# New orders for the two lanes of a hand-woven transformer kernel

## The chip, the cores and the metric

The kernel runs on one core of a Trainium2 chip. The metric is device time in microseconds for one execution, the median of several runs. TensorE (PE in the rows; PEld is its weight load), VectorE (DVE), ScalarE (ACT), GpSimd (POOL) and SyncE (SP, which issues most DMAs) each run their own instruction stream and meet at semaphores. TensorE's clock has two levels here, 1.2 and 2.4 GHz; the profile gives the granted clock as a share of the higher one, so a stretch at 0.50 ran at the lower level throughout.

## The reference

Four layers, each an attention part and a feed-forward part with a residual, are applied to x of 4 batches x 512 tokens x 256 channels, with a context of the same shape. Cut to its frame:

```python
x = x + L0_xattn(layernorm(x), ctx)   # 16 heads, local window 128 + 16 global tokens, rope
x = x + L0_ffn(layernorm(x))          # light ffn + 256 routed tokens; 4 x 12 coordinate-descent steps over each row
x = x + L1_xattn(layernorm(x), ctx)   # band of +-20 keys
x = x + L1_ffn(layernorm(x))          # 4 experts of 8, top 2, and a depthwise convolution
x = x + L2_xattn(layernorm(x), ctx)   # linear attention on "focused", top-11-of-16 sparse features
x = x + L2_ffn(layernorm(x))          # 8 experts, top 2, and a shared expert
x = x + L3_xattn(layernorm(x), ctx)   # causal attention, cross attention, small ffn, three layernorms
x = x + L3_ffn(layernorm(x))          # gated ffn of 768 with integer weights
```

Batches don't depend on each other; within a batch the eight parts follow one another.

## The kernel before

The work on one batch is cut in two halves. FIRST is layers L0 and L1 (146 named chunks), SECOND is layers L2 and L3 (93 chunks). There are four stages. Stage 0 runs FIRST of batch 0 alone. Stages 1 and 2 weave FIRST of batch 1 (2) with SECOND of batch 0 (1). Stage 3 weaves FIRST and then SECOND of batch 3, which are one lane there, with SECOND of batch 2. In each stage a string of "f" and "s" says from which lane the next chunk comes: WEAVE in stages 1 and 2, END in stage 3 (lines 142 to 149). `order_of` turns a string into a list of chunks, and `interleaved` runs every engine's own part of each chunk in that list's order. So the strings set the order of the instructions in all five streams at once, and nothing else; each stream is in order, so an instruction that waits holds up all behind it on its engine.

The chunks that matter below, in their order in FIRST: `n0` to `vg` (norm, projections), `u0` to `u39` (36 units of windowed attention and a drain; scores, mask and maximum on DVE, exponential on ACT, transposes and products on PE), `wo`, `n1` to `xt1` (norms, keys and values of later layers), `c0` to `c47` with `l` and `e` between them (the coordinate-descent chain: a DVE row sum and a one-column matmul per step, with the matmuls of the dense ffn of layer L0 let in behind each step), `rank` to `n3a` (top-256 selection, norm, band attention `s1 p1 o1`, norm), `xt3` to `d3` (L1's experts).

In SECOND: `n4 n4a xt4 qp` (norm, queries), `qf1` to `qf12` (the focus: ACT log and exp, then on DVE 64 MAX8 and 64 MATCH_REPLACE8 cut into `qf4` to `qf11`), `qt y yt o4` (linear attention), `n5` to `r5` (norm, router), `g8 u8 y80 y81` (shared expert), `r5b s5 s5b s5c` (routing, scatter of rows by POOL, loads back by SP), `t0` to `t16` (15 expert tiles in a pipeline of three steps), `gather g9 u9 y90 y91 joined`, `n6` to `v60`, `a0` to `a5` and `b0` to `b5` (the two attentions of L3), `n6b nt h6 f6 n6c n6d n7 n7a xt7` (norms and small ffn), `m0` to `m5` and `y70 y71` (the last ffn).

One more thing hangs on END. The chunks of SECOND of batch 3 that come after the last "s" are taken to run alone, and where a normalised tile is waited for in one of them, `normed_T` (line 570) puts filler matmuls of 512 bf16 columns on TensorE ahead of the transposes, by `keep_clock` (line 568):

```python
ALONE = set(SECOND[-(len(END) - len(END.rstrip("f"))):])
...
                def fillers(chunk, n):
                    return n if chunk in alone else 0
...
                normed_T(b, 7, h_, normed + 6, banks, fillers("xt7", 46))
```

Of the kernel before, what the change touches and what calls it, by code (L numbers as in the profile page):

```python
# [119 lines left out]
for n_ in range(STEPS):  # L120
    CHAIN.append(f"c{n_}")
    if n_ % ITERS == ITERS - 1 and n_ < STEPS - 1:
# [16 lines left out]
SECOND += ["n6", "v61", "n6a", "xt6", "kq0", "kq1", "v60"] + [f"a{t}" for t in range(NT + 2)] + ["at", "q61"]  # L139
SECOND += [f"b{t}" for t in range(NT + 2)] + ["n6b", "nt", "h6", "f6", "n6c", "n6d", "n7", "n7a", "xt7"]  # L140
SECOND += [f"m{m}" for m in range(6)] + ["y70", "y71"]
WEAVE = ("sfsfffsffsffsfffsffsfsfsfffsfsffsfffsfsffsfsfsffsfsffsfsfsfsfsssfssfssffsfffffssfssfsfsfsfsfsffsffsf"
         "sfsffffsffsfffssffsssfffffsfsfsffsfssffsfsfsffsfffssffffsfsfssffsfsffffffsfffsffsfffsfsfsfffsfffffsf"
         "fsfsfffsffsffssfssffsfsffsffsfssfffsffs")

END = ("ffffsffsfffsffsssfffffffsfsffsfffsfffsfffffffffffffffffffffsfffffffsfsffssfffssffffsffffsfffffsfffff"
       "ffsfffsffsffffffffffssfffffffffffffsffssfsffsffffsffffffffsssfsfsffffffsfsffffffffffffsfsffsfsffsffs"
       "ffsfsfssssfffsfsfssfsffssfsfsfffffsfssfsfsssfsfffsfsffsffsffsffsffsfsfsfffsfsffffsfffsssffffffsffsfs"
       "fffffffsffssfsfsffffffsffffffsff")
assert WEAVE.count("f") == len(FIRST) and WEAVE.count("s") == len(SECOND)  # L150
assert END.count("f") == len(FIRST) + len(SECOND) and END.count("s") == len(SECOND)


def order_of(stage):

    names = (iter(FIRST + SECOND if stage == NB - 1 else FIRST), iter(SECOND))
    weave = "f" * len(FIRST) if stage == 0 else END if stage == NB - 1 else WEAVE
    return [("fs".index(c), next(names["fs".index(c)])) for c in weave]

ALONE = set(SECOND[-(len(END) - len(END.rstrip("f"))):])

# [2363 lines left out]
```

How the kernel before makes its waits and increments, by code:

```python
        def got(eng, key):  # L513
            eng.wait_ge(psum_filled[PLACE[key][0]], PLACE[key][1] + 1)
            return psb(key)
# [1 line left out]
        def in_sbuf(eng, key):  # L518
            eng.wait_ge(psum_taken[PLACE[key][0]], PLACE[key][1] + 1)
# [1 line left out]
        def wait_piece1(eng, b, i):  # L522
            n = len(PIECES1) * b + i
            eng.wait_ge(chunk1_loaded[n % NSLOT1], 16 * (n // NSLOT1 + 1))
# [1 line left out]
        def wait_piece2(eng, b, i):  # L527
            if lane_of(b) == 0:
                wait_piece1(eng, NB, i)
                return
            n = len(PIECES2) * b + i
            eng.wait_ge(chunk2_loaded[n % NSLOT2], 16 * (n // NSLOT2 + 1))
# [12 lines left out]
            def room(key, at):  # L546
                assert key not in PLACE, key
                PLACE[key] = (at, placed[at])
                if placed[at]:
                    pe.wait_ge(psum_taken[at], placed[at])
                placed[at] += 1
                return psb(key)
# [1 line left out]
            def full(ins, key):  # L555
                ins.then_inc(psum_filled[bank(key)], 1)
# [13 lines left out]
            def normed_T(b, s, half, n, banks, idle=0):  # L570
                o = [room((b, f"xT{s}", h), next(banks)) for h in range(2)]
                keep_clock(o[0], idle)
                for t in range(NT):
                    pe.wait_ge(xn_ready[half], NT * n + t + 1)
                    for h in range(2):
                        ins = T.transpose(o[h][:, tok(t)], xn[half][:, t, h * P:(h + 1) * P], ident)
                        if t == NT - 1:
                            full(ins, (b, f"xT{s}", h))
```

## Time and profile before

| | us |
|---|---|
| three runs | 1731.65, 1739.76, 1730.31 |
| median | 1731.65 |
| profiled execution, its own time | 1741.05 |
| its span (first to last instruction) | 1739.3 |
| TensorE busy | 1567.2 |
| VectorE busy | 1102.3 |
| ScalarE busy | 516.1 |
| mean granted clock of TensorE | 0.911 |

The profiled execution took 9.4 us longer than the median. A busy TensorE is not one at its peak: at the lower clock the same matmul fills twice the time. So its busy time has to be read beside the granted clock of the same stretch.

### The profile page before, as it was taken

The page shows a single profiled execution, that of the slowest core. Times are in us where ns is not written, and L with a number is a line of the kernel's source. Part 1 is how long each engine was busy: PE and PEld are TensorE (multiplying, and loading weights), DVE is VectorE, ACT ScalarE, POOL GpSimd, SP SyncE. Part 2 cuts the span into 40 slices and gives each one's busy share as a digit, 9 for nine tenths or more (in the row PEclk, how much of TensorE's full clock was granted, in tenths as well). Part 3 has the DMA queues.
Part 4 walks back from the last instruction along what each step waited for, and adds up shares of the span by engine and source line. Part 5 has one row for each costly group of instructions (what it writes and reads, how often), then busy time and mean ns, then how long its engine had stood idle before and what let it go on. Part 6 is the DMA issues. An engine that isn't in the chain of part 4 may idle for free.

```text
span 1739.3 us, 25240 instructions
## 1 busy us (share of the span) xinstructions
PE 1567.2 (90%) x8336; PEld 1045.5 (60%) x8336; DVE 1102.3 (63%) x4708; ACT 516.1 (30%) x1130; POOL 217.8 (13%) x339
## 2 busy tenths in 40 slices
PE   7998998889999799889999889889998988998869
PEld 3565554558866556456866656445666675785535
DVE  4665767765557865775556885655777666436552
ACT  2325113323443212223343220322342231232220
POOL 2001002020120211002120110100102002203010
PEclk9999999679999899798999989855898999999989
DMA  8000111035520102005531102100006252562100
GB/s 362 2 35 23 48 52 49 1 118 173 177 80 31 49 28 91 25 22 186 194 110 55 49 28 81 47 1 1 25 19 224 73 163 74 203 213 88 37 19 24
DMA packets 42465, 142.54 MB, mean 82 GB/s; under 512 B 4833, under 2 KB 20193, under 8 KB 39905
## 3 DMA queue, kind: packets, MB, share of 16 engines
q1 hardware_dynamic: 39264, 132.53, 22.5%
q0 software_dynamic: 3072, 8.39, 1.4%
q8 instruction: 69, 1.13, 0.3%
q14 instruction: 60, 0.48, 0.1%
HBM read 123.74 MB, written 17.17 MB: 81 GB/s over the span
## 4 chain that ended last, share of the span: by engine, by line
PE 69%; DVE 17%; ACT 5%; issue 3%; DMA 3%; POOL 2%; SPq 0%; DVEq 0%; ACTq 0%; POOLq 0%
PE ps L562 40%; PE ps L650 4%; PE ps L716 3%; PE ps L665 2%; PE ps L739 2%; PE ps L863 2%; PE ps L699 2%; ACT one L1569 2%; PE ps L577 2%; PE ps L568 2%; DVE small L1784 2%; PE ps L935 1%; DVE ps L1952 1%; PE ps L646 1%; DVE two L1893 1%
## 5 line engine op out<-in xcount | busy, mean ns | idle before, releaser
L562 PE MATMUL ps<-xnT,ring 128*128 128x512 f32 x544 | 257.5, 623 | 5.0 <-DVE xnT L1778 2.6
L562 PEld LDWEIGHTS ps<-xnT,ring 128*128 128x128 f32 x544 | 106.0, 200 | 128.1 <-issue 121.7
L1569 ACT ACTIVATE one<-ps,small 128x288 f32<-128x288 f32 (+2 forms) x256 | 104.7, 458 | 242.0 <-DVE small L1952 242.0
L1952 DVE CUSTOM_DVE_ANT_0 ps<-ps,constb 128x288 f32<-128x288 f32 (+2 forms) x256 | 99.6, 431 | 58.1 <-PE ps L650 44.9
L562 PE MATMUL ps<-ring,two 128*128 128x256 f32 x516 | 130.9, 398 | 2.3 <-DVE two L2350 1.3
L562 PE MATMUL ps<-two,ring 128*128 128x128 f32 (+1 forms) x768 | 117.1, 307 | 9.1 <-DVE two L2284 5.3
L1977 DVE COPY one<-ps 128x512 f32<-128x512 f32 (+1 forms) x144 | 85.8, 596 | 49.9 <-PE ps L665 45.2
L863 PEld LDWEIGHTS ps<-small,onesk 128*128 128x128 f32 x384 | 65.4, 194 | 84.3 <-DVE small L2033 59.7
L1367 POOL TENSOR_SCALAR small<-small 128x4 f32<-128x4 f32 x44 | 13.1, 298 | 815.6 <-DVE small L1787 815.6
L562 PEld LDWEIGHTS ps<-two,ring 128*128 128x128 f32 x768 | 97.4, 199 | 24.0 <-issue 23.7
L650 PE MATMUL ps<-one 32*128 32x288 f32 (+1 forms) x384 | 80.5, 501 | 34.6 <-ACT one L1569 24.9
L562 PEld LDWEIGHTS ps<-ring,two 128*128 128x128 f32 x516 | 98.2, 200 | 21.6 <-issue 6.8
L665 PE MATMUL ps<-const,one 128*128 128x128 f32 x448 | 95.3, 341 | 0.5 <-ACT one L1569 0.5
L1827 DVE TENSOR_TENSOR x<-x,ps 128x512 f32<-128x512 f32 x56 | 38.1, 684 | 74.3 <-PE ps L562 74.1
L1502 ACT ACTIVATE two<-ps 128x256 f32<-128x256 f32 (+1 forms) x126 | 54.0, 443 | 99.3 <-PE ps L562 31.6
L739 PE MATMUL ps<-ring,one 128*128 128x256 f32 x256 | 82.1, 414 | 0.0
L665 PEld LDWEIGHTS ps<-const,one 128*128 128x128 f32 x448 | 59.1, 168 | 36.3 <-issue 33.7
L863 PE MATMUL ps<-small,onesk 128*128 128x1 f32 x384 | 64.5, 237 | 17.7 <-DVE small L2033 16.8
L650 PEld LDWEIGHTS ps<-one 32*128 32x128 f32 x384 | 36.9, 229 | 63.8 <-ACT one L1569 30.3
L577 PE MATMUL ps<-const,xn 128*128 128x128 f32 x224 | 39.4, 329 | 38.0 <-DVE xn L1795 38.0
L716 PE MATMUL ps<-one,ring 128*128 128x512 f32 x128 | 72.9, 665 | 0.0
L562 PE MATMUL ps<-ring,one 128*128 128x256 f32 x300 | 71.0, 386 | 1.4 <-ACT one L1502 0.8
(356 smaller groups left out, 2950.4 us busy)
## 6 DMA issues: line engine op xcount, KB each, us to landing
ring<-in_experts SPq DMA_DIRECT2D x60, 768.0 KB, 4.5
ring<-in_first SPq DMA_DIRECT2D x16, 1024.0 KB, 4.8
ring<-in_first SPq DMA_DIRECT2D x12, 768.0 KB, 4.5
ring<-in_wint SPq DMA_DIRECT2D x12, 768.0 KB, 4.2
ring<-in_second SPq DMA_DIRECT2D x8, 768.0 KB, 4.6
two<-slots_in SPq DMA_DIRECT2D x9, 640.0 KB, 6.0
slots_out<-two SPq DMA_DIRECT2D x45, 128.0 KB, 4.3
ring<-in_second SPq DMA_DIRECT2D x8, 512.0 KB, 4.2
```

What stands on the lines that cost most here:

```text
L562: ins = T.matmul(out_, lhs(k), rhs(k), start=start and k == ks[0], stop=stop and k == ks[-1])
L577: ins = T.transpose(o[h][:, tok(t)], xn[half][:, t, h * P:(h + 1) * P], ident)
L650: full(T.matmul(o[:, 0:WIN[qt]], q, Kf[r, g, WSTART[qt]:WSTART[qt] + WIN[qt]], start=True, stop=True), keys[j])
L665: ins = T.transpose(o[:, tok(j * len(blocks) + c)], probs[:, slot_of(u), j, start:start + P], ident)
L716: ins = T.matmul(o, heavy(m)[0][:, k, :], xhT[:, k, :], start=(k == 0), stop=(k == 1))
L739: ins = T.matmul(ot, hH[:, m, tok(t)], heavy(m)[1], start=False, stop=(m == 7))
L863: ins = T.matmul(chain[:, n:n + 1], onesk[:, :], rs[:, n % 2:n % 2 + 1], start=True, stop=True)
L1502: taken(A(dst, o if src is None else src(o), ACT.Copy), key)
L1569: taken(A(probs[:, slot_of(u), j, 0:WIN[qt]], psb((b, "S", u, j))[:, 0:WIN[qt]], ACT.Exp, bias=nm[:, u % 2, j:j + 1], scale=-1.0), (b, "S" ...
L1827: taken(V.tensor_tensor(xs, xs, got(dve, key), ALU.add), key)
L1952: V.tensor_tensor_reduce(out=o, in0=o, in1=KB("mask0")[:, WOFF[qt]:WOFF[qt] + WIN[qt]], scale=-1.0, scalar=BIG, op0=ALU.add, op1=ALU.min, ...
L1977: taken(V.tensor_copy(PTs[:, (u - 2) % 4, 0:w], o[:, 0:w]), (b, "PT", u - 2))
```

## The change

Only the two strings change; each has as many "f" and "s" as before, so each lane keeps its chunks in their order.

```diff
-WEAVE = ("sfsfffsffsffsfffsffsfsfsfffsfsffsfffsfsffsfsfsffsfsffsfsfsfsfsssfssfssffsfffffssfssfsfsfsfsfsffsffsf"
-         "sfsffffsffsfffssffsssfffffsfsfsffsfssffsfsfsffsfffssffffsfsfssffsfsffffffsfffsffsfffsfsfsfffsfffffsf"
-         "fsfsfffsffsffssfssffsfsffsffsfssfffsffs")
+WEAVE = ("fffffsfffsffsffsffssffffsfsffssffsfsfsffsfssfsffsfsffsffsfsfsfssssfssfsfsfffffssfsfsfsfsfsfsfsfsffsf"
+         "sfsfffffsfffsfssffsssffsfffffssffffsffsfsfsfsfffsfsffffffffsfffffsffsffsfsfsffsfsfsfsfsfsfssfsffffsf"
+         "fsffsffsfsfssfsfsffsfssfsfffssffsfffffs")
-END = ("ffffsffsfffsffsssfffffffsfsffsfffsfffsfffffffffffffffffffffsfffffffsfsffssfffssffffsffffsfffffsfffff"
-       "ffsfffsffsffffffffffssfffffffffffffsffssfsffsffffsffffffffsssfsfsffffffsfsffffffffffffsfsffsfsffsffs"
-       "ffsfsfssssfffsfsfssfsffssfsfsfffffsfssfsfsssfsfffsfsffsffsffsffsffsfsfsfffsfsffffsfffsssffffffsffsfs"
-       "fffffffsffssfsfsffffffsffffffsff")
+END = ("ffffsfffffsfsffsfssfffffsfffsfsfsfsfsffsfsffssffffsfffffffffsfffffsffsfffffsfffsfffsffffsfssffsfsssf"
+       "sffffffffffffffffffsfffffffsffsfsffffffffffffffsfsfsfffffffffffsfffsfsfsffffsfsfsfffsffffffffsfsffss"
+       "fsfsffffffffffssssffssfsffsfssfsfffffsffsfsssffffsfsffsffsffsffssffsffsfffsfsfffffsfffssffffsffsfsff"
+       "sffffffffssfsfsfsfffsfsfffffffff")
```

Spelled out, for stages 1 and 2:

- start: before `n4`, `n4a`, `xt4`, `qp` lead; after `n0 k0 n0a k1 f0` go first, and `qf3` to `qf6` lie after `vg` to `u2` where they lay after `q1` to `vg`
- chain: `v60 a0` from after `c16` to after `e2` and `c28`; `a1` to `a5` from beside `c20` to `l2` to beside `c30` to `l3`; `at q61 b0` likewise later; `b5` nearly as before
- behind the chain: before `rank`, `h6`, `kv rankx n2`, `f6`, `n2a xt2`, `n6c`, `s1 p1`, `n6d n7`, `o1`, `n7a xt7`, `n3 n3a`, `m0`, `xt3`, `m1`; after `nt`, `rank kv`, `h6`, `rankx n2`, `f6`, `n2a`, `n6c`, `xt2`, `n6d n7`, `s1`, `n7a`, `p1`, `xt7`, `o1 n3`, `m0`, `n3a`, `m1 m2`, `xt3`

For stage 3:

| chunks of batch 2 | beside which chunks of batch 3, before | after |
|---|---|---|
| `qf8` to `qf12` | after `u29`, `u36`, `u37`, `u39` | after `u6`, `u8`, `u9`, `u11` |
| `qt`, `y`, `yt`, `o4` | after `n1`, `n1`, `kp`, `lse` | after `u15`, `u24`, `u29`, `u31` |
| `n5`, `n5a` | after `c3`, `c10` | after `u36`, `u39` |
| `xt5`, `r5`, `g8`, `r5b`, `u8`, `s5`, `s5b`, `y80`, `y81` | spread from `e1` to `c37` | spread from `n1` to `light` |
| `s5c`, `t0` to `t6` | after `c41`, then `kv` to `n3a` | after `c15`, then `c22` to `rank` |
| `t7` to `t14` | from `n4` to `qf8` | from `n2` to `n4` |
| `t15 t16 gather g9 u9 y90 y91` | after `qf9` to `y` | from `n4a` to `qf12`; none lies between `qf2` and `qf12` |
| `n6` to `a0` | from `yt` to `s5b` | from `qf12` to `xt5` |
| `a1` to `m4` | from `y80` to `nt` | nearly the same places, `m` chunks one or two later |
| `m5`, `y70`, `y71` | after `h6`, `xt7`, `m5` | after `f6`, `n7`, `n7a` |

After its last "s" the new END has 9 "f" where the old has 2. So `ALONE` grows from `y70 y71` to `xt7 m0 ... m5 y70 y71`, and `xt7` of batch 3 gets its 46 filler matmuls.

## Rows read from the trace of the kernel before

**Rows 1.** The page: TensorE's busy time, and its granted clock in 40 slices

```profile
PE 1567.2 (90%) x8336; PEld 1045.5 (60%) x8336; DVE 1102.3 (63%) x4708; ACT 516.1 (30%) x1130; POOL 217.8 (13%) x339
...
PEclk9999999679999899798999989855898999999989
```

**Rows 2.** Windows, stages 1 to 3: length, busy us, granted clock, DMA

```profile
266.00:682.00 416.00, 381.13 (x2042) 259.06 (x2040) 275.76 (x1180) 127.38 (x281) 54.40 (x82) 0.90 0.24 79
682.00:1087.00 405.00, 370.41 (x2029) 251.63 (x2028) 272.10 (x1166) 127.06 (x281) 51.39 (x79) 0.92 0.25 82
1087.00:1739.30 652.30, 574.39 (x2845) 392.13 (x2843) 386.73 (x1637) 180.56 (x392) 81.08 (x112) 0.88 0.24 81
```

**Rows 3.** Windows inside stage 3: busy us of PE, PEld, DVE, ACT, POOL

```profile
1113.00:1140.00 27.00, 20.61 (x198) 11.43 (x198) 17.95 (x118) 7.72 (x20) 0.42 (x1) 0.68 0.11 39
1140.00:1226.00 86.00, 77.40 (x452) 43.80 (x452) 51.73 (x238) 22.63 (x56) 3.78 (x16) 0.50 0.00 1
...
1257.00:1325.00 68.00, 63.62 (x274) 41.30 (x274) 47.60 (x369) 24.76 (x38) 9.13 (x10) 0.92 0.21 74
1325.00:1399.00 74.00, 66.48 (x361) 50.98 (x362) 52.62 (x158) 16.86 (x44) 9.21 (x11) 0.95 0.36 118
1399.00:1465.00 66.00, 52.04 (x290) 42.09 (x288) 44.06 (x277) 20.07 (x45) 9.32 (x11) 0.97 0.50 156
```

**Rows 4.** Windows in stage 1, same columns: among the units, behind the chain

```profile
330.00:390.00 60.00, 52.73 (x324) 33.62 (x324) 41.72 (x154) 15.75 (x36) 10.96 (x17) 0.80 0.23 78
...
576.00:622.00 46.00, 35.73 (x125) 22.89 (x124) 37.39 (x115) 11.90 (x20) 13.47 (x14) 0.74 0.18 60
```

**Rows 5.** PE timeline: the global transpose ends every second attention unit, stage 0

```profile
92.65 0.27 PE L671 MATMUL ps<-const,one 128*128 128x128 f32 x1
...
97.59 0.27 PE L671 MATMUL ps<-const,one 128*128 128x128 f32 x1
```

**Rows 6.** The same in stage 3

```profile
1190.44 0.42 PE L671 MATMUL ps<-const,one 128*128 128x128 f32 x1
...
1197.50 0.42 PE L671 MATMUL ps<-const,one 128*128 128x128 f32 x1
```

**Rows 7.** PE timeline, stage 1: xt7, then m0

```profile
612.76 1.38 PE L577 MATMUL ps<-const,xn 128*128 128x128 f32 x8 [2.73 <-DVE xn L1795]
614.98 6.51 PE L562 MATMUL ps<-xnT,ring 128*128 128x512 f32 x8 [0.83 <-ACT xnT L1502]
```

**Rows 8.** PE timeline, stage 3: y, chain wait, qp, qt, xt6 with xt5

```profile
1235.93 2.45 PE L990 MATMUL ps<-small,two 128*128 128x136 f32 x16 [0.94 <-ACT two L1502]
...
1310.70 0.59 PE L863 MATMUL ps<-small,onesk 128*128 128x1 f32 x2 [2.92 <-DVE small L2033]
...
1402.77 3.69 PE L562 MATMUL ps<-ring,xnT 128*128 128x256 f32 x16 [0.98 <-DVE xnT L1778]
...
1442.98 1.04 PE L593 MATMUL ps<-const,one 128*128 128x128 f32 x8
...
1465.35 3.68 PE L577 MATMUL ps<-const,xn 128*128 128x128 f32 x16 [5.38 <-DVE xn L1795]
```

**Rows 9.** DVE timeline, stage 3: one of four MAX8 chunks (qf5)

```profile
1115.39 1.30 DVE L1885 MAX8 two<-two 128x8 f32<-128x16 f32 x16
```

**Rows 10.** Chain of waits: fillers in stage 0, a MATCH_REPLACE8 chunk, an expert tile

```profile
201.34 12.52 PE ps L568 x58
...
306.39 2.36 DVE two L1893 x16
...
402.82 2.65 PE ps L562 x20
```

**Rows 11.** PE timeline, the end: xt7, y70 of batch 2, m0 to m5

```profile
1691.52 1.94 PE L577 MATMUL ps<-const,xn 128*128 128x128 f32 x8 [11.20 <-DVE xn L1795]
1693.26 6.66 PE L562 MATMUL ps<-ring,two 128*128 128x256 f32 x24
1699.75 20.76 PE L562 MATMUL ps<-xnT,ring 128*128 128x512 f32 x48
```

## The prediction

> **What bounds the kernel now.** I read the page first, for how busy TensorE is and at which clock, then windows by stage, then windows inside the last stage, and last the timelines at the places where chunks move.
>
> The page shows TensorE busy for 90% of the span, with a clock that falls to about half in several places [rows 1]. The windows by stage say what that costs [rows 2]. Stage 1 takes 416.0 us and stage 2 takes 405.0 with the same order and the same idle time (34.9 and 34.6 us). The clock is 0.90 in the one and 0.92 in the other. A mean of 0.90 between the levels 0.5 and 1 is 20% of the stretch at the lower level, so 83 us against 65. Some 18 us more of low clock go with 11 us more of span: a low microsecond costs about half a microsecond here. Stage 3 idles 77.9 us and has 24%, some 157 us, at the low level. So TensorE bounds nearly every stage, in three parts: its work at full clock, what the low clock adds, and its waits. The change leaves the first as it is, but for 46 fillers; it can only move the other two.
>
> Inside stage 3 [rows 3], the attention units u11 to u39 (1140 to 1226) run wholly at 0.50, TensorE 90% busy, VectorE 60%. Two units take 7.06 us there (1190.44 to 1197.50) [rows 6] against 4.94 in stage 0 (92.65 to 97.59) [rows 5], where three fillers per unit are included. So the low clock costs 1.06 us a unit, some 26 us over the 24 units' time of that window. Of the idle time of stage 3, 14.0 us lie in 1399 to 1465, and 11.2 in one wait before the last `xt7` [rows 11].
>
> Busy time alone would price the window higher: half of 77.4 us, 39. The Trainium skill (Perfetto Trace Analysis, Identifying the Most-Contended Engine) says that matmul busy time is no good measure of the distance to the roofline, since the instructions are pipelined. The trace agrees: by pace the price is 26 us, not 39. The sum below goes by pace.
>
> **The change, stages 1 and 2 (WEAVE).** The chunks behind the chain matter. Behind it, in 576 to 622 of stage 1, TensorE idles 10.3 us and is at the low level for half of the time [rows 4], since VectorE (81% busy) goes through the ranks, three norms of SECOND and two of FIRST. Before, `xt7` waits 2.73 us, `m0` 0.83 us, and `m0` takes 6.51 us [rows 7] where one such chunk takes 3.46 at full clock (20.76 for six, [rows 11]). The new order puts `xt7` two chunks earlier, and `m0`, `m1` and `m2` ahead of `xt3`, where before only `m0` was. So 6.9 us of matmuls come out of the full stretch behind and lie under the wait for `n3`. They can take back at most the waits (3.6 us), the slow part of `m0` (3.0 us) and some of the 10.3 idle. Against that, `n6d n7` now stand on VectorE ahead of the maxima of `s1`, and `p1` waits for these. Bounds a stage: 3 us lost to 9 gained. I take 5 gained, nearest to the two rows, so 10 for two stages.
>
> The new start leads with FIRST and puts `qf3` to `qf6` among the units. That is VectorE work moved within a stretch that it fills anyway. I cost it at nothing; bounds 3 us either way. If the units had no other cover, four chunks at 1.30 us [rows 9] would show, 5.2 us. `v60` to `b4` later in the chain move TensorE work within a full stretch: nothing.
>
> **Stage 3 (END).**
>
> *Units with the focus.* `qf8` to `qf11`, 4 x 2.36 us [rows 10], come into u6 to u11. Before, they lay in the slow stretch, where VectorE had 34 us free: they cost nearly nothing. In 1113 to 1140 VectorE has 9 us free [rows 3], but in pieces. Loss 0 to 9.4 us; I take 4.
>
> *qt, y, yt, o4* (1.04, 2.45, 1.04 and 3.69 us [rows 8], 8.2 in all) move from a stretch at full clock into the slow one. At the low level they cost 8.2 us more, less some of the 8.6 us of gaps there. But whole matmuls among the units may raise the clock for a while, and each unit then saves 1.06 us. If none rises: 8 lost. If it stays up from `y` (u24) to u39: 16 gained, so 8 net. I take 1 lost: about five units' worth of higher clock. `n5` and `n5a` hide in the free VectorE time.
>
> *Chain.* Before, it takes 68 us, idles 4.4, of which 2.92 is one wait behind `r5b` and `s5` on VectorE [rows 8], and is 16% of the time at the low level (11 us, worth 5 at most) [rows 3]. After, `r5b` to `s5b` lie ahead of the chain, beside `kp`, `vp` and `xt1`, and `t0` to `t6` stand in it. A tile is 2.65 us of matmuls [rows 10], hardly less anywhere. Bounds 2 lost to 9 gained; I take 5 gained.
>
> *Ranks to n4.* 7.5 us idle and 7 at the low level, worth 3.7. The tiles now stand at `xt2` and `xt3` too, where TensorE waited for norms. 0 to 9 gained; I take 5.
>
> *The focus of batch 3.* Here something is lost. Before, nine tiles fill the time from `qp` to `qt`, 40.2 us (1402.77 to 1442.98) [rows 8]. After, seven of them have been done earlier, for some 20 us of TensorE time, and between `qp` and `qt` there are only `t16 g9 u9 y90 y91`, about 15 us with `qp` itself. The path cannot shrink as much: its eight focus chunks alone are 4 x 1.30 + 4 x 2.36 = 14.6 us of VectorE, behind a log and an exp. I put it at 36 us. What comes back: 4 us there, `kq0 kq1 v60` (6.9 us of matmuls, done by `xt5`), and part of the wait for the gather of 5.38 us before `xt6` [rows 8]. So 20 - 4 - 7 - 2 = 7 lost; bounds 3 (the whole wait goes) and 16 (the later chunks are missed beside the scatter).
>
> *The end.* `f6` ends at 1691.52 - 11.20 = 1680.3 [rows 11], and the span 59.0 us later; with `m5`, ahead of `f6` before, that is 62.5. After `f6` now come `m5` (3.5), `y70` and `y71` (5.5 each, by [rows 8]'s 3.69 for 16) and then 46 fillers at 12.52/58 = 0.216 us [rows 10], 9.9 us: 24.4 us. VectorE's norms, with `m5`'s two products in between, are ready after about 15. So the fillers, which wait for nothing, hold `xt7` back by 9 us. Before, 47.8 us lie between `xt7` and the end (1691.52 to 1739.3); of these `y70` and `y71` of batch 2 go (11), and so does what the low clock put on `xt7` and `y70` (0.9 and 1.2); a copy of 0.9 and a wait of about 2, which those two covered, come to light. That leaves 37.6, and with 24.4 it is 62.0. I cost it at nothing. If the clock were low without them, they would earn more; if the norms are ready sooner, they cost 2 more.
>
> **Sum.** WEAVE -10; END 4 + 1 - 5 - 5 + 7 + 0 = +2; together -8 us. On the profiled execution's own 1741.05 us that gives 1733; on the median of 1731.65, 9.4 lower, 1723.5. A difference of 0.5% (8.7 us) is about what a measurement of this kernel tells from none, so the forecast lies just inside, on the faster side.
>
> **The rivals.**
>
> *The clock rises in stage 3's units* (0.22). For it: in 330 to 390 of stage 1, with `yt` to `y81` among the units, the clock was 0.80 [rows 4]. Against: the slow stretch of 86 us held on at 90% busy. `y` to `n5a` then take 12 us less: 1711.
>
> *The focus bubble decides* (0.20), the case on the other side. Its place is `qf3` to `qf12` of batch 3. If the bubble costs 16 instead of 7 and the early focus chunks 9 instead of 4, the sum is +6; and if WEAVE gives half of its 10, +11: 1742. It decides as soon as bubble and early focus cost 18 together with WEAVE at 5. For it speaks that VectorE must run ten chunks in a row.
>
> *The orders trade one wait for another* (0.12). All moves are within what TensorE must do, nothing is taken out, and the fillers add 9.9 us of work: 1731 to 1733.
>
> The forecast itself has 0.46, half of it beyond 0.5% (its own range is 1715 to 1732). Faster by over 0.5%: 0.23 + 0.22 = 0.45. Slower: 0.15 of the bubble case, 0.02 of the trade: 0.17. Within 0.5%: 0.38. The range goes from 1704, the clock case with WEAVE at its better bound, to 1742, the bubble case.
>
> **What would show it.** Stages 1 and 2 some 5 us shorter each, with less idle time and a higher clock in their windows behind the chain. In stage 3: u12 to u39 at 0.50 but for short rises at `y` and `o4`; no wait of 2.9 us in the chain; some 20 us of idle TensorE between `qp` and `qt` of batch 3; 46 matmuls of 512 bf16 columns before the last `xt7`, no idle time ahead of it. The prediction is wrong if the stages' starts differ by more than the terms, or if the units of stage 3 run at full clock.

## The result, and the profile after

| | us | ratio to before |
|---|---|---|
| before, runs beside it | 1740.49 (1730.31 to 1747.46, 20 runs) | |
| changed kernel | 1721.93 (1713.40 to 1730.91, 20 runs) | 0.9902, 95% interval 0.9882 to 0.9921 |
| profiled execution of the changed kernel | 1724.68, span 1722.9 | |

The change makes the kernel faster by 1.0%. The forecast of 1723.5 lies 1.6 us above the median, and the range, 1704 to 1742, held every run. That the number is so near is luck. The forecast was a change of -8 us, counted from 1731.65, the median of three runs of the kernel before; the median of its twenty runs is 1740.49, and the change beside it is -17 us by the ratio, twice the forecast. The terms were off too: WEAVE, put at -10, gives nothing that can be measured by itself, and END, put at +2, gives -10.6. The later sections show this.

The page of the changed kernel, TensorE's busy time and its granted clock in 40 slices, beside [rows 1]:

```profile
PE 1551.7 (90%) x8382; PEld 1041.7 (60%) x8382; DVE 1101.9 (64%) x4708; ACT 512.8 (30%) x1126; POOL 218.2 (13%) x339
...
PEclk9999999688999899788999999857899998899999
```

TensorE has 46 instructions more (the fillers) and is busy for 15.5 us less: what went is time at the low clock. The windows of stages 1 to 3, columns as in [rows 2]:

```profile
264.70:675.30 410.60, 376.62 (x2034) 258.06 (x2035) 275.58 (x1177) 126.69 (x280) 53.59 (x82) 0.91 0.25 80
675.30:1081.50 406.20, 371.22 (x2036) 254.50 (x2035) 275.25 (x1177) 126.44 (x280) 53.37 (x82) 0.92 0.25 83
1081.50:1722.90 641.40, 562.78 (x2891) 386.66 (x2889) 385.04 (x1637) 178.45 (x390) 81.64 (x112) 0.91 0.25 82
```

Stages 1 and 2 together are 4 us shorter than in [rows 2], stage 3 is 10.9 shorter and its clock has gone from 0.88 to 0.91. So the reader looks at stage 3 first. I cut it at four landmarks that both kernels have: first score of the units, last global transpose (the line of [rows 6]), last step of the chain, `qt` of batch 3, end. Windows of these four stretches (A to D below), first the kernel before, then the changed one:

```profile
1113.30:1222.90 109.60, 95.53 (x629) 53.73 (x630) 66.57 (x323) 30.07 (x75) 3.90 (x17) 0.54 0.03 10
1222.90:1324.80 101.90, 95.00 (x429) 65.53 (x427) 74.92 (x500) 38.55 (x66) 15.00 (x20) 0.92 0.17 60
1324.80:1443.00 118.20, 103.95 (x570) 80.79 (x570) 83.24 (x392) 33.67 (x83) 10.62 (x13) 0.96 0.45 145
1443.00:1739.30 296.30, 256.12 (x1125) 178.51 (x1123) 144.67 (x378) 66.73 (x137) 43.63 (x47) 0.95 0.27 92
```

```profile
1107.20:1215.70 108.50, 90.47 (x678) 55.18 (x678) 77.15 (x410) 32.18 (x79) 5.33 (x19) 0.67 0.03 10
1215.70:1316.10 100.40, 96.99 (x489) 69.48 (x488) 67.19 (x423) 39.48 (x75) 14.69 (x19) 0.97 0.35 117
1316.10:1426.30 110.20, 87.48 (x478) 67.63 (x477) 79.83 (x384) 28.60 (x68) 17.29 (x20) 0.94 0.38 121
1426.30:1722.90 296.60, 264.65 (x1154) 180.47 (x1154) 143.44 (x377) 66.73 (x137) 36.86 (x40) 0.95 0.26 86
```

A holds 8 us more of matmuls (`qt`, `y`, `yt`, `o4`) and is no longer. B holds six more tile chunks, `t0` to `t5` (60 matmuls more in all) in the same time, with 3.4 us idle where there were 6.9. C has lost these six and 8 us. D is as long as before, with the fillers in it; idle time there is 32.0 us instead of 40.2.

Inside A, beside [rows 3], and `y` among the units:

```profile
1140.00:1177.00 37.00, 31.59 (x175) 17.78 (x175) 23.17 (x76) 11.64 (x27) 0.95 (x4) 0.55 0.00 1
1177.00:1216.00 39.00, 34.74 (x271) 23.87 (x269) 27.28 (x90) 12.80 (x32) 4.02 (x14) 0.85 0.01 1
1181.00:1208.00 27.00, 23.34 (x206) 15.31 (x205) 19.49 (x60) 9.96 (x25) 2.14 (x9) 1.00 0.00 1
```

```profile
1177.08 3.95 PE L990 MATMUL ps<-small,two 128*128 128x136 f32 x16
...
1183.52 0.27 PE L671 MATMUL ps<-const,one 128*128 128x128 f32 x1
1188.38 0.27 PE L671 MATMUL ps<-const,one 128*128 128x128 f32 x1
```

Some 4 us after `y` begins the clock goes up and stays there for 27 us; for the last 7.5 us of A it is low again. While it is up, two units take 4.86 us (1183.52 to 1188.38), against 7.06 in [rows 6].

The focus of batch 3: `qp`, then the wait before `qt`; and the first tile of batch 3 (TensorE's timeline):

```profile
1395.68 3.69 PE L562 MATMUL ps<-ring,xnT 128*128 128x256 f32 x16 [1.05 <-DVE xnT L1778]
...
1426.28 1.97 PE L593 MATMUL ps<-const,one 128*128 128x128 f32 x8 [13.54 <-DVE one L1898]
...
1485.49 0.90 PE L1052 MATMUL ps<-const,one 128*128 128x128 f32 x3 [4.27 <-DMA one<-slots_in]
```

From `qp` to `qt` are 30.6 us, where [rows 8] have 40.2, and TensorE waits for 13.54 of them for the last focus chunk. The end, which answers to [rows 11]:

```profile
1664.98 10.60 PE L562 MATMUL ps<-ring,two 128*128 128x256 f32 x48 [1.05 <-DVE two L1837]
1675.41 10.09 PE L568 MATMUL ps<-constb 128*128 128x512 bf16 x46
1685.34 1.04 PE L577 MATMUL ps<-const,xn 128*128 128x128 f32 x8
1687.20 20.84 PE L562 MATMUL ps<-xnT,ring 128*128 128x512 f32 x48 [0.83 <-ACT xnT L1502]
```

The wait of 11.20 us is gone, 46 fillers stand there, and from `xt7` to the end are 37.6 us.

### The profile page after: what moved, and what is told of

Its sections match the earlier page's. It is cut to its first block, busy times and chain, and to the rows that moved or that the text cites. A ratio compares the mean times of both kernels' runs of the same rounds, so it can differ in the third digit from the quotient of the medians.

```text
span 1722.9 us, 25327 instructions
## 1 busy us (share of the span) xinstructions
PE 1551.7 (90%) x8382; PEld 1041.7 (60%) x8382; DVE 1101.9 (64%) x4708; ACT 512.8 (30%) x1126; POOL 218.2 (13%) x339
## 4 chain that ended last, share of the span: by engine, by line
PE 73%; DVE 16%; ACT 4%; issue 3%; DMA 3%; POOL 2%; SPq 0%; DVEq 0%; POOLq 0%; ACTq 0%
PE ps L562 41%; PE ps L716 4%; PE ps L650 3%; PE ps L739 3%; PE ps L568 2%; PE ps L665 2%; PE ps L863 2%; PE ps L699 2%; DVE two L1893 2%; ACT one L1569 2%; PE ps L577 2%; PE ps L646 1%; PE ps L935 1%; DVE ps L1952 1%; DVE small L1784 1%
## 5 line engine op out<-in xcount | busy, mean ns | idle before, releaser
L562 PE MATMUL ps<-xnT,ring 128*128 128x512 f32 x544 | 252.0, 612 | 3.3 <-DVE two L1834 1.2
L562 PE MATMUL ps<-two,ring 128*128 128x128 f32 (+1 forms) x768 | 113.3, 302 | 6.7 <-DVE two L2284 6.4
L562 PEld LDWEIGHTS ps<-ring,two 128*128 128x128 f32 x516 | 98.2, 199 | 30.6 <-DVE two L2350 9.7
L650 PE MATMUL ps<-one 32*128 32x288 f32 (+1 forms) x384 | 76.0, 476 | 37.1 <-ACT one L1569 25.6
L665 PE MATMUL ps<-const,one 128*128 128x128 f32 x448 | 90.9, 328 | 0.5 <-ACT one L1569 0.5
L1827 DVE TENSOR_TENSOR x<-x,ps 128x512 f32<-128x512 f32 x56 | 38.3, 684 | 62.7 <-PE ps L562 62.5
L1502 ACT ACTIVATE two<-ps 128x256 f32<-128x256 f32 (+1 forms) x126 | 54.9, 444 | 77.3 <-PE ps L562 38.3
L2033 DVE TENSOR_SCALAR_CACHE_REDUCE small<-small,ps 128x4 f32<-128x4 f32 x176 | 38.6, 219 | 51.4 <-PE ps L863 49.7
```

What stands on the lines that cost most here:

```text
L562: ins = T.matmul(out_, lhs(k), rhs(k), start=start and k == ks[0], stop=stop and k == ks[-1])
L650: full(T.matmul(o[:, 0:WIN[qt]], q, Kf[r, g, WSTART[qt]:WSTART[qt] + WIN[qt]], start=True, stop=True), keys[j])
L665: ins = T.transpose(o[:, tok(j * len(blocks) + c)], probs[:, slot_of(u), j, start:start + P], ident)
L1502: taken(A(dst, o if src is None else src(o), ACT.Copy), key)
L1827: taken(V.tensor_tensor(xs, xs, got(dve, key), ALU.add), key)
L2033: V.tensor_scalar(jc, ev, level, 0.0, ALU.min, ALU.add, accum_out=rs[:, n % 2:n % 2 + 1]).then_inc(rowsum_ready, 1)
```

## The experiments

Each ratio is to the kernel before, run beside it on the same chip; 0.1% is 1.7 us. A string is cut in the diffs to the lines that differ.

### 1. The two strings apart, the fillers, the tiles in the focus

**The new WEAVE with the old END.** The diff is that of WEAVE above, without that of END.

> The new WEAVE with the old END. Theory 'the two strings act by themselves': stages 1 and 2 give what the traces showed between their first attention units and those of stage 3, with the start of stage 1, 6.5 us in all, so 0.9963 of the kernel before; stage 3 stays at 626 us from its first unit to the end. Rival 'the later clock depends on where stage 3 begins': stage 3 moves by several us though its order is the old one, and the ratio is near 1.000 or near 0.990.

Measured: 1735.95 us beside 1734.74; ratio 1.0003 (0.9979 to 1.0026). WEAVE alone gives nothing. The ratio is the rival's, its mechanism is not: by the profile stage 3 takes 625.6 us from its first unit to the end, where the kernel before takes 626.0.

**The old WEAVE with the new END.** The diff is that of END above alone.

> The old WEAVE with the new END. Theory 'the two strings act by themselves': 10 us less, 0.9943, all of it behind the first unit of stage 3, and the clock in units u24 to u35 of stage 3 at 1.00 as in the changed kernel. Rival 'the clock's rise there is luck of where stage 3 starts': the units run at 0.50 throughout, and the ratio is 0.998 to 1.002.

Measured: 1725.40 us; ratio 0.9939 (0.9915 to 0.9962). END alone gives 10.6 us, as the theory said; the mean clock from `y` to the last transpose is 0.94 in this profile, not the 1.00 expected.

**No fillers.** The changed kernel with

```diff
-                normed_T(b, 7, h_, normed + 6, banks, fillers("xt7", 46))
+                normed_T(b, 7, h_, normed + 6, banks, 0)
```

> The changed kernel without the 46 filler matmuls ahead of the last xt7. Theory 'the fillers only delay': they ran for 9.9 us while the normed tile was ready 0.4 us after they began, so about 9 us less than the changed kernel, 0.985 of the kernel before, with the clock still at 1.00 behind, since TensorE has no idle time ahead of them. Rival 'they hold the clock up': without them m0 to m3 run at the lower level and nothing or only 2 us is gained, 0.989 or more.

Measured: 1710.34 us; ratio 0.9871 (0.9836 to 0.9906), between the two ratios expected. The end in its timeline decides for the theory:

```profile
1662.09 10.60 PE L562 MATMUL ps<-ring,two 128*128 128x256 f32 x48 [1.05 <-DVE two L1837]
1672.52 1.04 PE L577 MATMUL ps<-const,xn 128*128 128x128 f32 x8
```

`xt7` follows `y71` at once, so the norms were ready. From the start of `y70` to `xt7` are 10.4 us instead of 20.4, and what follows takes the same 37.6 us: the fillers cost 9.9 us and earn nothing.

**Tiles back into the focus.** In the changed kernel `t12` goes to after `n4`, `t13` after `n4a`, `t14` after `qp`, `t15` after `qf1`, `t16` and `gather` after `qf2`, `g9` after `qf4`, `u9` after `qf6` of batch 3.

```diff
...
-       "sffffffffffffffffffsfffffffsffsfsffffffffffffffsfsfsfffffffffffsfffsfsfsffffsfsfsfffsffffffffsfsffss"
-       "fsfsffffffffffssssffssfsffsfssfsfffffsffsfsssffffsfsffsffsffsffssffsffsfffsfsfffffsfffssffffsffsfsff"
+       "sffffffffffffffffffsfffffffsffsfsffffffffffffffsfsfsfffffffffffsfffsfsfsffffsfsffffffffffffsfsffsfsf"
+       "ssffsffsffffffssssffssfsffsfssfsfffffsffsfsssffffsfsffsffsffsffssffsffsfffsfsfffffsfffssffffsffsfsff"
...
```

> The changed kernel with t12 to t16, gather, g9 and u9 of batch 2 put later in stage 3, so that four expert tiles lie between n4 and qf2 of batch 3 and g9, u9 among the focus chunks. Theory 'the focus of batch 3 leaves TensorE idle (13.5 us in one wait) and the tiles fill it': 6 to 8 us less than the changed kernel, 0.986, with the wait before qt under 5 us. Rival 'the tiles stood where TensorE waited as well': no gain, 0.989 to 0.992, with idle time between xt3 and n4 in place of it. Rival 'the gather comes too late': a wait of over 3 us for the gathered rows.

Measured: 1723.30 us; ratio 0.9931 (0.9907 to 0.9955). No gain, as the first rival said, but not for its reason alone. TensorE's timeline of it, `qp` and `qt`:

```profile
1388.49 3.69 PE L562 MATMUL ps<-ring,xnT 128*128 128x256 f32 x16 [0.99 <-DVE xnT L1778]
...
1424.61 1.97 PE L593 MATMUL ps<-const,one 128*128 128x128 f32 x8 [8.12 <-DVE one L1898]
```

The chain's end to `xt4` is 3.5 us shorter (74.0 against 77.5). The wait before `qt` falls from 13.54 to 8.12, but `qp` to `qt` grows from 30.6 to 36.1. VectorE's timeline shows why, here from the MAX8 chunks of this kernel, then the same of the changed kernel:

```profile
1405.52 3.76 DVE L1885 MAX8 one<-one 128x8 f32<-128x16 f32 x48
1409.20 1.26 DVE L1834 SCALAR_TENSOR_TENSOR two<-two,ps 128x512 f32<-128x512 f32 x2
...
1412.62 1.31 DVE L1885 MAX8 one<-one 128x8 f32<-128x16 f32 x16
```

```profile
1410.62 4.99 DVE L1885 MAX8 one<-one 128x8 f32<-128x16 f32 x64
```

The products of `g9` stand between the MAX8 chunks and wait for TensorE themselves, 3.4 us in all, and the chunks begin 17.0 us after `qp` instead of 14.9. So filling the bubble costs the path what it gives TensorE: 3.5 us gained ahead of it, 5.5 lost in it.

### 2. The clock among the units, and half of WEAVE

**Fillers in the units, old and new order.** One line in either kernel; in stage 3 each unit gets three fillers ahead of its scores:

```diff
-                idle = 3 if alone else 0
+                idle = 3 if alone or b == NB - 1 else 0
```

> The kernel before, with three filler matmuls ahead of the scores of each attention unit of stage 3 too (stage 0 has them already), and nothing else. They add 120 matmuls of 0.216 us, 26 us of TensorE work in stage 3, and should keep its clock at 1.00 there. Clock theory (the low clock in stage 3's units costs 1.06 us a unit by pace, fillers included): units u11 to u39 at 1.00, from the first score to the last global transpose some 20 to 26 us less than the 109.6 us before; ratio 0.985 to 0.989. Rival (the units are held by VectorE and by waits, not by the clock; the higher clock only turns into idle time): 5 us less at most, or none, ratio 0.997 to 1.005.

Measured: 1744.86 us beside 1733.81; ratio 1.0069 (1.0041 to 1.0097). Neither theory had a loss. (The 36 units take 108 fillers, not the 120 that the expectation counts.)

> The changed kernel with the same three filler matmuls a unit in stage 3. Clock theory (what the new END gains from y to the chain is the higher clock from u24 to u36): there is less low clock left to take away, so this gains about 12 us on the changed kernel where the kernel before gains 20 to 26; ratio to the kernel before 0.982 to 0.984, and the time from the first score to the last global transpose of stage 3 is the same in both, within 3 us. Rival (the gain of END in that stretch is the moved work itself, not the clock): the gap between the two kernels stays as it is, ratio 0.975 to 0.978.

Measured: 1740.17 us; ratio 1.0048 (1.0026 to 1.0070), 25 us above the changed kernel. Again neither. First, where the loss lies in the first of the two. Stretch A up to the first scores of `u12`, in the kernel before and then with fillers:

```profile
1113.30:1140.10 26.80, 20.71 (x198) 11.40 (x198) 17.68 (x117) 7.72 (x20) 0.12 (x1) 0.67 0.09 37
```

```profile
1112.60:1152.00 39.40, 31.20 (x233) 13.60 (x235) 17.16 (x115) 7.74 (x20) 0.00 (x0) 0.74 0.05 22
```

The first twelve units, which are short, lose 12.6 us, though their clock is no lower; the rest of A takes 81.6 us instead of 82.8, at a clock of 0.94 instead of 0.50. How a filler is paid can be seen in the timeline (both transposes, then one turn of a unit: fillers, scores, mask, exponential, next fillers):

```profile
1195.03 0.27 PE L671 MATMUL ps<-const,one 128*128 128x128 f32 x1
...
1199.47 0.81 PE L568 MATMUL ps<-constb 128*128 128x512 bf16 x3
1200.21 0.75 PE L650 MATMUL ps<-one 32*128 32x288 f32 x4
...
1201.00 0.47 DVE L1952 CUSTOM_DVE_ANT_0 ps<-ps,constb 128x288 f32<-128x288 f32 x1 [0.90 <-PE ps L650]
...
1201.39 0.27 PE L671 MATMUL ps<-const,one 128*128 128x128 f32 x1
...
1201.62 0.89 ACT L1569 ACTIVATE one<-ps,small 128x288 f32<-128x288 f32 x2 [2.29 <-DVE small L1952]
...
1202.65 0.81 PE L568 MATMUL ps<-constb 128*128 128x512 bf16 x3 [0.99 <-ACT one L1569]
```

In a woven stage the scores of all units go into one pair of banks (`at = 2 * (u % 2) if alone else 0`). The fillers use the same bank, so they start only when the exponential has read the unit before, and stand in the loop scores, mask, exponential, scores. Two units take 6.36 us at full clock with fillers, 4.86 at full clock without, 7.06 at the low level without. The difference of 1.50 is six fillers, of which three are busy for 0.81. In stage 0, where the banks alternate, two units with the same fillers take 4.94 [rows 5]; that stage has no second lane either, so the bank as the cause is read from the timeline and not tested alone. So a filler in this loop of waits is paid in full, and the two kernels answer nothing on what END's clock is worth.

**The linear attention behind the units.** In the changed kernel `qt` goes to after `u38`, `y` `u39`, `yt` `wo1`, `o4` `n1`, `n5` `kt1`, `n5a` `n1a`, and `xt5` to `y80` some chunks later.

```diff
-END = ("ffffsfffffsfsffsfssfffffsfffsfsfsfsfsffsfsffssffffsfffffffffsfffffsffsfffffsfffsfffsffffsfssffsfsssf"
+END = ("ffffsfffffsfsffsfssfffffsfffsfsfsfsfsffsfsffssfffffffffffffffffffffffffffsfsffsfsfsfsffffssfssfsfsss"
...
```

> The changed kernel with one part of END undone: qt, y, yt, o4, n5 and n5a of batch 2 stand behind the attention units of stage 3 (after u38 to n1a) instead of after u15 to u39, and xt5 to y80 a few chunks later as they must; the rest is the new order. Clock theory (the matmuls of y, yt and o4 in the units raise the clock from u24 to u36): the units stay at 0.50 to the last one, and the time is 8 to 12 us above the changed kernel, ratio to the kernel before 0.995 to 0.998. Rival (the clock would rise anyway, or what it gives is spent elsewhere): within 3 us of the changed kernel, ratio 0.989 to 0.992.

Measured: 1751.16 us; ratio 1.0098 (1.0068 to 1.0128), 29 to 34 us above the changed kernel: the sign of the clock theory, three times its size. Its windows, most of the units, then from the last transpose to the chain, then the chain:

```profile
1140.00:1224.00 84.00, 74.52 (x430) 41.67 (x430) 47.04 (x174) 22.71 (x57) 3.77 (x16) 0.50 0.00 1
1224.80:1280.50 55.70, 47.52 (x228) 34.97 (x226) 33.66 (x122) 16.01 (x32) 7.27 (x12) 0.92 0.06 20
1280.50:1344.20 63.70, 60.39 (x312) 43.06 (x310) 40.09 (x324) 25.70 (x47) 8.08 (x8) 0.97 0.50 168
```

Without the linear attention among them the units stay at 0.50 to the last, and A takes 115.4 us, though it holds 8 us of matmuls less. The larger part is in B, 119.4 us against 100.4: the linear attention, two norms and the router follow one another there and wait for each other.

**Half of WEAVE.** The kernel before, with WEAVE's new order only from `nt` on.

```diff
...
-         "fsfsfffsffsffssfssffsfsffsffsfssfffsffs")
+         "fsffsffsfsfssfsfsffsfssfsfffssffsfffffs")
```

> The kernel before with the new WEAVE only from nt on (the order behind the chain in stages 1 and 2: xt7 two chunks earlier, m0 to m2 ahead of xt3, y70 and y71 earlier); start and chain as before, old END. Theory (the part behind the chain gains its 4 to 8 us a stage, and the new start and chain lose about as much, which is why the whole new WEAVE showed no difference): 8 to 12 us less, ratio 0.993 to 0.996, with the time from the last step of the chain to the next stage's first unit shorter by 4 to 8 us. Rival (the part behind the chain only moves the low clock elsewhere): no difference, ratio 0.998 to 1.002.

Measured: 1731.65 us; ratio 0.9989 (0.9967 to 1.0012). Not told apart from nothing by time, as the rival had it. By the traces, the last step of the chain to the next stage's first unit takes 129.0 and 126.9 us, where six profiles with the whole old WEAVE have 128.3 to 133.5 (mean 131.0 of twelve stages) and six with the whole new one 125.1 to 126.0.

### 3. END in layers, and what would be best

**The units' part alone; then the router's too.** The old END with the new places of `qf8` to `n5a`; and with those of `xt5` to `s5c` as well (this one in the diff, the end of the second line of both is as before):

```diff
-END = ("ffffsffsfffsffsssfffffffsfsffsfffsfffsfffffffffffffffffffffsfffffffsfsffssfffssffffsffffsfffffsfffff"
-       "ffsfffsffsffffffffffssfffffffffffffsffssfsffsffffsffffffffsssfsfsffffffsfsffffffffffffsfsffsfsffsffs"
+END = ("ffffsfffffsfsffsfssfffffsfffsfsfsfsfsffsfsffssffffsfffffffffsfffffsffsfffffsfffsfffsffffsfssffsfsssf"
+       "sffffffffffffffffffsffffffffffffffffffffffffffffffffffffffsssfsfsffffffsfsffffffffffffsfsffsfsffsffs"
...
```

> The kernel before with the first part of the new END alone: qf8 to n5a of batch 2 stand among stage 3's units as in the new END, everything from xt5 on stands at its old place. Old WEAVE. Theory (this part is where most of END's 10 us come from: y, yt and o4 among the units lift the clock, and their 8 us of matmuls leave the stretch behind): from the first score to the last global transpose 4 to 6 us less than 109.6, the stretch from there to the chain some 6 us shorter; 9 to 12 us less in all, ratio 0.993 to 0.995. Rival (the moves in the units only pay together with the router and the tiles, whose work fills the space that they leave): 0 to 4 us less, ratio 0.998 to 1.000.

Measured: 1729.84 us beside 1733.35; ratio 0.9978 (0.9954 to 1.0003), the rival's.

> As the kernel with the units' part alone, and xt5 to s5c of batch 2 at their new places too (ahead of the chain, s5c after c15); the tiles t0 to t16 and all behind them at their old places. Theory (the router ahead of the chain takes the wait of 2.9 us and the low clock out of it, at the price of a longer stretch between units and chain): 2 to 4 us less than the units' part alone, ratio 0.991 to 0.993, chain 62 us or less. What is left to the whole new END (0.9939 with the old WEAVE) is then the tiles, which give 0 to 3 us back or lose them. Rival (tiles decide): this one stays at 0.994 or above and the step to the whole new END is a gain of 5 us or more by the tiles.

Measured: 1714.20 us; ratio 0.9889 (0.9856 to 0.9921). A and B of the first, then of the second:

```profile
1106.90:1211.90 105.00, 84.91 (x677) 52.19 (x678) 76.96 (x410) 32.20 (x79) 4.77 (x18) 0.72 0.03 11
1211.90:1313.90 102.00, 90.39 (x381) 61.41 (x379) 63.80 (x413) 36.52 (x62) 14.99 (x19) 0.90 0.16 60
```

```profile
1111.00:1215.80 104.80, 84.74 (x677) 52.01 (x677) 76.81 (x409) 32.19 (x79) 4.58 (x18) 0.72 0.03 11
1215.80:1302.80 87.00, 81.56 (x382) 54.40 (x380) 63.42 (x413) 34.04 (x60) 15.20 (x19) 1.00 0.27 93
```

The first shortens A by 4.6 us, though 8 us of matmuls come in, and takes these out of B, which stays at 102: they turned into idle time (11.6 us) and a clock of 0.90. In the second, B does the same matmuls (x382 and x381) in 87 us, with 5.4 idle at full clock. The router's chunks ahead of the chain take 15 us out. So in the first kernel A is as the theory said and the rest as the rival did, and the second beats both theories: the units pay little alone, and the router pays much more than 2 to 4 us on top.

**Mixed WEAVE, no fillers; old WEAVE, no fillers.** Both have the new END and `0` fillers before the last `xt7`. The first takes WEAVE's new start (to `qf12`) and new order from `nt` on, and the old one between them.

```diff
-WEAVE = ("fffffsfffsffsffsffssffffsfsffssffsfsfsffsfssfsffsfsffsffsfsfsfssssfssfsfsfffffssfsfsfsfsfsfsfsffsf"
-         "sfsfffffsfffsfssffsssffsfffffssffffsffsfsfsfsfffsfsffffffffsfffffsffsffsfsfsffsfsfsfsfsfsfssfsffffsf"
+WEAVE = ("fffffsfffsffsffsffssffffsfsffssffsfsfsffsfssfsffsfsffsfsfsfsfsssfssfssffsfffffssfssfsfsfsfsfsffsffsf"
+         "sfsffffsffsfffssffsssfffffsfsfsffsfssffsfsfsffsfffssffffsfsfssffsfsffffffsfffsffsfffsfsfsfffsfffffsf"
...
```

> The new END without the 46 filler matmuls ahead of the last xt7, with a WEAVE put together: new start (to qf12), old order from qt to nt, new order behind the chain. Theory (the new WEAVE gains 6 us a stage between the last step of the chain and the next stage's first unit, and loses 4 of them where its tiles t1 to t8 come later among the units u29 to u36 and the clock rises later): the stretch from the first global transpose to the last back at 50 us in both stages, 4 to 6 us a stage less than the new WEAVE has, ratio 0.979 to 0.983. Rival (the state of the clock at the start of each stage makes the 4 us, not the place of the tiles): the stretch stays at 50 to 56 us, ratio 0.986 to 0.989.

Measured: 1712.45 us; ratio 0.9864 (0.9831 to 0.9898).

> The new END without its 46 filler matmuls, with the old WEAVE. By the sum of the parts measured so far (END 0.9939 with the old WEAVE, fillers worth 9 to 10 us): ratio 0.988 to 0.989, from the last xt7 to the end 37.6 us as with fillers. Rival (without fillers the clock falls in the last stretch with this WEAVE too often, or the gain was the new WEAVE's): 0.991 or above.

Measured: 1712.91 us; ratio 0.9875 (0.9840 to 0.9910), as expected or just below.

Of stage 2, from the first global transpose to the last: mixed WEAVE; new WEAVE (without fillers); new WEAVE (the changed kernel):

```profile
785.50:834.10 48.60, 46.10 (x409) 35.95 (x408) 28.53 (x85) 20.10 (x55) 4.80 (x16) 1.00 0.56 178
```

```profile
786.00:842.40 56.40, 53.70 (x410) 40.92 (x409) 29.82 (x89) 21.06 (x57) 6.73 (x18) 0.85 0.55 184
```

```profile
787.80:837.90 50.10, 47.82 (x410) 37.03 (x409) 28.51 (x85) 20.19 (x55) 4.71 (x16) 0.96 0.56 184
```

With the tiles at their old places the stretch takes 48.4 and 48.6 us in stages 1 and 2, as that theory said. But the first part of the units takes 90.6 and 85.7 there, 3.6 above the old order's mean, so the time shows no gain. The four kernels without fillers (the one with the router's part and the old end among them) lie at 0.9864 to 0.9889, each inside the intervals of the others and all below the changed kernel's 0.9902, which three of the four intervals still reach. Their medians (1710.3 to 1714.2) were taken beside another sample of the kernel before than its 1721.9 was, so ratios are compared. Which of them is best is not settled.

The profile of the mixed WEAVE shows one thing more. Its stage 3 has the new END, and from `y` to the last transpose:

```profile
1175.50:1219.80 44.30, 40.20 (x270) 27.09 (x269) 27.37 (x89) 12.91 (x32) 3.44 (x14) 0.73 0.01 1
```

The clock rose after `y` here too, but fell again after 7 us and stayed low for 20. A takes 115.4 us in this execution, and 104.7 with the same END and the old WEAVE.

## Why the prediction came out right, and which steps were not

The time came out inside the range, and the forecast number beside the median, by two accidents: the change was twice the forecast one, and the kernel before was slower in its twenty runs than in the three that the forecast was counted from. What follows goes by terms.

**The bound.** TensorE's low clock and its waits were what could move, and they did: the matmuls are the same, and busy time fell by 15.5 us in spite of the fillers. This step held.

**WEAVE (predicted -10, measured +0.5, from -3.6 to +4.5).** The step behind the chain held: `xt7` now waits for nothing and `m0` to `m2` run at full clock (10.57 us for three), as the timeline of stage 1 shows beside [rows 7]; the window there idles 9.4 us, hardly less than the 10.3 of [rows 4], but at a clock of 0.89 instead of 0.74.

```profile
607.35 1.11 PE L577 MATMUL ps<-const,xn 128*128 128x128 f32 x8
...
613.49 10.57 PE L562 MATMUL ps<-xnT,ring 128*128 128x512 f32 x24
```

```profile
576.00:624.00 48.00, 38.62 (x138) 23.80 (x139) 40.60 (x120) 13.05 (x23) 13.34 (x14) 0.89 0.17 58
```

From the last step of the chain to the next first unit 5 to 6 us a stage are gained. What failed is "I cost it at nothing" of the new start, and the tiles among the units, which the prediction did not name. Twelve stages with the old order (six profiles) and twelve with the new have these means: first unit to first global transpose 84.6 and 86.0 us; from there to the last 50.0 and 53.7; chain 98.0 and 98.4; together 5.5 lost, about what is gained behind. The new order places `t2` to `t7` a unit later, and there the clock falls in some executions (56.4 us at 0.85) and not in others (50.1 at 0.96). With the old places it was 50 us in all twelve. The mixed WEAVE, with two stages, shows that the order between `qf12` and `nt` makes the difference in this stretch. It takes back other moves than the tiles' too, so that these are the cause is likely, not shown; nor is it shown that the same gain can be had in time.

**Units and linear attention (predicted +4 and +1, measured -3.8, from -8.0 to +0.5).** The price of the low clock, 1.06 us a unit by pace, held: 7.06 - 4.86 = 2.20 for two. TensorE's transposes at 0.42 and 0.27 us are busy for half as long again at the low level, not twice. The Trainium skill (TensorE: Matmul & The Clock Gate, Terms) puts the penalty at the low-clock time times one less the clock ratio, half of it here; the trace gives 31% of a unit's time. A part of the loop is VectorE's and ScalarE's, which may be why. The failed step is "about five units' worth of higher clock": in the changed kernel the clock stayed up for 27 of the 39 us from `y` to the last transpose, which hold some twelve units, and in three other profiles (END alone, its units' part, the router's part too) it did not fall again before that transpose. The focus chunks among the first twelve units cost 2.4 to 4.3 us, near the 4 foretold (30.7 to 31.1 us for these units, 26.8 to 28.3 with the old END). That is the mechanism of the rival "the clock rises in stage 3's units". Its size, 12 us from `y` to `n5a`, was not reached there alone: the linear attention's vacated space behind the units came out as idle time until the router filled it. That the linear attention raises the clock is shown: taken out, it stays at 0.50, and with it in, it rises after `y` in all nine profiles. How long it then stays up is not set by the order: over the stretch from `y` the eight profiles without fillers there have means from 0.73 to 0.94.

**Chain (predicted -5, measured about -15, give or take 7).** Here the error is largest. The prediction priced the wait of 2.92 us and the low clock of the chain, and let the work that leaves it (`g8`, `u8`, `y80`, `y81`, four chunks of 3.5 to 3.6 us) cost as much ahead of it. Half of it lies there in idle time: from the last transpose to the chain takes 31.3 us with the units' part alone and 38.3 with the router as well, 7 more for some 14 of work, while the chain goes from 70.7 to 48.7. And the clock, worth "5 at most" in the prediction, was worth more. Over both stretches together idle time falls by 6.2 us (11.6 to 5.4), and the same matmuls are busy for 8.8 us less (90.4 to 81.6) at a clock of 1.00 instead of 0.90. No tiles stand in this chain; with `t0` to `t5` in it, it takes 60.0 us, against 68.0 in the kernel before. The 15 is the step from 0.9978 to 0.9889; 7 are the two half-widths, 4.3 and 5.7 us, added as squares. The windows A and B say the same, 102.0 to 87.0.

**Ranks and the focus of batch 3 (predicted -5 and +7).** The bubble came, 15 us of idle TensorE where some 20 were foretold. (Before, eight tile chunks lie there, `t9` to `t16`, not nine.) "I put it at 36 us" failed: the path from `qp` to `qt` is 30.6 us, and was 36.1 with more work beside it. "`kq0 kq1 v60` (6.9 us), and part of the wait for the gather" failed too, in the other direction. From `qt` to the first tile of batch 3 are 59.2 us after and 60.3 before:

```profile
1443.00:1503.30 60.30, 49.70 (x234) 36.14 (x232) 34.07 (x117) 10.74 (x23) 17.00 (x19) 0.94 0.33 117
```

```profile
1426.30:1485.50 59.20, 49.82 (x217) 35.55 (x217) 33.33 (x116) 10.94 (x23) 10.39 (x12) 0.87 0.27 88
```

Of the 9 us credited 1 came. TensorE idles about as long (9.4 and 10.6 us), and is busy for as long with 17 matmuls fewer, for the clock is 0.87 instead of 0.94: after the wait of 13.54 us the stretch begins at the low level, and `y` takes 3.96 us, against 2.45 in [rows 8]. The wait for the rows that the scatter brings back is 4.27 us instead of 1.55. The low clock behind a bubble is a price that the prediction did not name. By the traces, B and C together take 202.6 us with the router's part alone and 206.5 to 209.6 with the tiles moved too (both with the old WEAVE, with and without fillers): 4 to 7 lost, where the three steps, without the 9 us credited behind `qt`, would have given 11. The two errors cancel in part. In time, router's part against the whole new END without fillers, which has this and the new end in it, is 0.9889 against 0.9875: -2, not told apart from nothing.

**The end (predicted 0).** Its two parts held: 37.6 us from `xt7` to the end, and 9.9 of fillers. The prediction had "the fillers hold `xt7` back by 9 us"; the run without them gives 9.9 in the trace and 5 in the two ratios to before (0.9902 and 0.9871), with the old WEAVE 11 (0.9939 and 0.9875).

So the terms are, predicted and measured: WEAVE -10 and 0; units +5 and -4; chain -5 and -15; ranks, focus and end without fillers -8 and -2; fillers +10 and +11. Their sums are -8 and -10, against -17 for both strings together (0.9902). The new WEAVE on top of the new END shows -6 us by the ratios with fillers (0.9902 and 0.9939) and -1 without (0.9871 and 0.9875), each with an error of some 5 us or more. Whether WEAVE gives something once END is changed stays open, and with it the 7 us between -10 and -17.

## What to carry to other kernels

Two strips of work that wait on each other's engine should be priced as a pair: the linear attention taken out of the crowded stretch gave nothing there until the router was moved into the room it left, and then 15 us. With both behind the units B took 119.4 us, and the kernel was slower than before (1.0098). The router ahead of the chain with the linear attention at its old places was not tried: it comes after it in the lane, and `n5a` stood after `c10`. Price the low clock by the pace of a whole loop turn at both levels in the same loop, banks and all, and count which whole matmuls between the small ones will lift it. Put a filler only where the trace shows TensorE idle at that very point for as long; ahead of a wait that is already over, or inside a loop that closes over the same bank, it is paid in full.

## What the runs showed of the hardware

- Fillers that raised the clock in stage 3's units (0.54 to 0.87 over A in the kernel before) made the kernels slower than the kernel before by 0.5 to 0.7%, and the changed one by 1.5%; two units at full clock with them (6.36 us) are little quicker than at 0.50 without (7.06), and the short first twelve units are 12.6 us slower.
- The busy share doesn't tell which level holds among small matmuls. After `y` the clock is at 1.00 for 27 us with TensorE busy for 86%, where the same units stay at 0.50 for 84 us at 89%. Nor does the order: it was up for 27 us in one execution and for 7 in another with the same END.
- After a wait of 13.54 us TensorE ran at the low level for some 7 us (the matmuls of `y` 3.96 us instead of 2.45).
- The same order of the same instructions took 50.1 and 56.4 us in two kernels' stage 2, at clocks of 0.96 and 0.85. The spread of a kernel's runs may be of this kind: of the changed kernel's, the quickest (1713.40 us) had a mean clock of 0.932 and the slowest (1730.91) 0.922. A difference of 3 us between two orders isn't told by 20 runs (the interval of the ratio is 3.4 us to either side).
